# Decoder layer: cross-attention outputs by batch in a ring of five PSUM banks

## What was changed

The value products of a batch (16 heads) are issued in one step by `cross_outputs`, into a place in the ring; the ring takes in the bank that was theirs and has five banks. The exponentials E32 go from four slots of one stage to two buffers of one batch. Group three (index 2) does its cross-attention a step later (`X_STEP`). The second score product of a step stands ahead of projection and late items. On SyncE the maximum rows are issued first in a step, and the key rows of the groups 2 and 3 a step sooner; on GpSimd the split of QT comes ahead of the softmax product. The statistics of the second norm come earlier in VectorE's steps below F0 = 33. The memset of the value bank is gone, and the warm-up products use another bank. `px_full` now counts batches.

```diff
--- before.py
+++ after.py
@@ -52,14 +52,13 @@
 Y_STEP = lambda g: UG * g + UG - 1 + PV_LAG
 PJ_STEP = lambda p: UB * p + UB - 1 + PV_LAG
 Q_STEP = lambda g: Y_STEP(g) + (0 if g == NG - 1 else 1)
-X_STEP = lambda g: Y_STEP(g) + (7 if g in (0, NG - 1) else 6)
+X_STEP = lambda g: Y_STEP(g) + (7,6,7,7)[g]
 SX_AT = (0, 0, 1, 2, 2, 3, 3, 4)
 ST_AT = lambda g: (5, 5, 6, 6, 7, 7, 8, 8) if g in (0, NG - 1) else (5, 5, 6, 6, 7, 8, 9, 9)
 SX_STEP = lambda x: X_STEP(x // UG) + SX_AT[x % UG]
 MX_STEP = lambda b: SX_STEP(UB * b + UB - 1) + 1
 ST_STEP = lambda m: X_STEP(m // UG) + ST_AT(m // UG)[m % UG]
-PX_STEP = lambda m: ST_STEP(m) + 2
-PXS_STEP = lambda b: PX_STEP(UB * b + UB - 1)
+PXS_STEP = lambda b: ST_STEP(UB * b + UB - 1) + 2
 X2_STEP = lambda b: PXS_STEP(b) + 3
 RT_STEP = lambda g: X2_STEP(GB * g + 1) + 1
 XV_STEP = lambda g: UG * g + Y_STEP(0) + 3
@@ -129,10 +128,12 @@
         out += [("pt", n - PT_LAG)] if 0 <= n - PT_LAG < NU else []
         out += setup_items(n)
         out += [("st", m) for m in range(NU) if ST_STEP(m) == n]
+        out += [("px", b) for b in range(B) if PXS_STEP(b) == n]
+        out += [("sx", x) for x in xs[1:]]
         out += [("pj", p) for p in range(2 * NG) if PJ_STEP(p) == n]
         out += late_items(n)
-        out += [("sx", x) for x in xs[1:]]
         out += [("dn", n - F0 - 1)] if 0 <= n - F0 - 1 < NF else []
+        out += [("dn", NF)] if n - F0 == NF else []
     return out
 
 
@@ -191,7 +192,7 @@
         KP = at("KP", 36, [P, 2, H, GP], BF16)
         XHAT = at("XHAT", 52, [P, B, D])
         XTF = at("XTF", 56, [D, NTOK])
-        E32 = at("E32", 52, [P, 4, HU * P])
+        E32 = [at("E32a", 52, [P, UB, HU * P]), at("E32b", 76, [P, UB, HU * P])]
 
         OT = at("OT", 60, [P, 2, UB * P])
         XV = at("XV", 67.5, [P, B, H, VC])
@@ -277,16 +278,17 @@
 
         bank = [stack.enter_context(nc.psum_tensor(f"bank{i}", [P, 512], F32)) for i in range(8)]
 
-        S_BANK, PX_BANK = (2, 3, 6), 5
+        S_BANK = (2, 3, 6)
         EXPERT = S_BANK
         g_bank = lambda f: bank[EXPERT[2 * f % 3]]
         u_bank = lambda f: bank[EXPERT[(2 * f + 1) % 3]]
-        SHARED = (0, 1, 4, 7)
+        SHARED = (0, 1, 4, 5, 7)
+        RING = len(SHARED)
 
         order = bank_order()
         place = {item: i for i, item in enumerate(order)}
         assert len(place) == len(order)
-        shared = lambda kind, i: bank[SHARED[place[kind, i] % 4]]
+        shared = lambda kind, i: bank[SHARED[place[kind, i] % RING]]
 
         dram = lambda name, shape, dt: nc.dram_tensor(name, shape, dt, kind="Internal").ap()
 
@@ -302,7 +304,7 @@
             exp_done sum_recip p_norm v_full v_done pt_full pt_done pv_full o_done pj_full y_added var_y rstd_y x_normed
             kt_done qt_full qh_done q_read qt_done rows_ready rows_out fixed_rows
             sx_full maxx_done mt_full mxh_done mxr_done mt_done st_full e32_done px_full
-            px_zero px_read ot_full num_done var_ready rstd_ready x2_normed x2t_full x2h_done x2l_done rw_split
+            px_read ot_full num_done var_ready rstd_ready x2_normed x2t_full x2h_done x2l_done rw_split
             router_full router_read route_exp weights_ready vparts_ready wh_done wl_done wd_in
             g_full u_full tanh_done gated hu_done dn_full y_read y_acc last_var last_rstd out_ready stored""".split()
         s = {n: sem(n) for n in names}
@@ -323,7 +325,7 @@
             if kind == "t":
                 return s["ks_done" if i % 2 else "qs_done"], i // 2 + 1
             name = {"xt": "xtf_done", "v": "v_done", "pt": "pt_done", "o": "o_done", "pj": "y_added",
-                    "qt": "q_read", "sx": "maxx_done", "st": "e32_done", "ot": "num_done", "mx": "mxr_done", "x2t": "x2l_done",
+                    "qt": "q_read", "sx": "maxx_done", "st": "e32_done", "px": "px_read", "ot": "num_done", "mx": "mxr_done", "x2t": "x2l_done",
                     "rt": "router_read", "dn": "y_read"}[kind]
             return s[name], i + 1
 
@@ -400,25 +402,25 @@
             for n in range(STEPS):
                 if n == 9:
                     fixed_rows()
+                for b in range(B):
+                    if MX_STEP(b) == n:
+
+                        sp.wait_ge(s["mt_done"], b + 1)
+                        c = slice(b % GB * P, (b % GB + 1) * P)
+                        for p in range(PARTS):
+                            sp.dma_start(QP[KMAX + p:KMAX + p + 1, b // GB % 2, :, c], MXT[0:H, b % 2, p, :]).then_inc(m_in[b], 16)
                 for g in range(NG):
                     if Q_STEP(g) + 2 == n:
                         queries_in(g)
                 for g in range(NG):
                     if KT_STEP(g) + 1 == n:
                         keys_out(g)
-                    if (10 + 2 * g if g < 2 else UG * g + 12) == n:
+                    if (10 + 2 * g if g < 2 else UG * g + 11) == n:
                         keys_in(g)
                 if n == 4:
                     for done, count in (("wql_done", 1), ("wkl_done", 1), ("wqk_low", 4)):
                         sp.wait_ge(s[done], count)
                     sp.dma_start(WD[:, :, :, :], down_w).then_inc(s["wd_in"], 16)
-                for b in range(B):
-                    if MX_STEP(b) == n:
-
-                        sp.wait_ge(s["mt_done"], b + 1)
-                        c = slice(b % GB * P, (b % GB + 1) * P)
-                        for p in range(PARTS):
-                            sp.dma_start(QP[KMAX + p:KMAX + p + 1, b // GB % 2, :, c], MXT[0:H, b % 2, p, :]).then_inc(m_in[b], 16)
                 for g in range(NG):
                     if Q_STEP(g) + 1 == n:
                         queries(g)
@@ -505,6 +507,12 @@
                         pool.wait_ge(s["mxr_done"], b + 1)
                         link(g.tensor_copy(MXT[:, b % 2, 1, :], MR[:, :]))
                         g.tensor_tensor(MXT[:, b % 2, 2, :], MR[:, :], MXT[:, b % 2, 1, :], ALU.subtract).then_inc(s["mt_done"], 1)
+                for grp in range(NG):
+                    if Q_STEP(grp) + 1 == n:
+
+                        pool.wait_ge(s["q_read"], grp + 1)
+                        link(g.tensor_copy(QT[:, 1, :], QR[:, :]))
+                        g.tensor_tensor(QT[:, 2, :], QR[:, :], QT[:, 1, :], ALU.subtract).then_inc(s["qt_done"], 1)
                 if n < NU:
 
                     pool.wait_ge(s["sum_recip"], n + 1)
@@ -522,12 +530,6 @@
                     bs = slice(GB * grp, GB * grp + GB)
                     g.tensor_tensor(Z[:, bs, :], WY[:, f % 2, :].rearrange("t (b h) -> t b h", b=GB),
                                     (Z if e else X2)[:, bs, :], ALU.add).then_inc(s["y_acc"], 1)
-                for grp in range(NG):
-                    if Q_STEP(grp) + 1 == n:
-
-                        pool.wait_ge(s["q_read"], grp + 1)
-                        link(g.tensor_copy(QT[:, 1, :], QR[:, :]))
-                        g.tensor_tensor(QT[:, 2, :], QR[:, :], QT[:, 1, :], ALU.subtract).then_inc(s["qt_done"], 1)
                 for grp in range(NG):
                     if KT_STEP(grp) == n:
 
@@ -674,9 +676,10 @@
                     if ST_STEP(m) == n:
 
                         act.wait_ge(s["st_full"], m + 1)
-                        if m >= 4:
-                            act.wait_ge(s["px_full"], m - 3)
-                        a.activation(E32[:, m % 4, :], shared("st", m)[:, :], ACT.Exp).then_inc(s["e32_done"], 1)
+                        b, u = divmod(m, UB)
+                        if b >= 2:
+                            act.wait_ge(s["px_full"], b - 1)
+                        a.activation(E32[b % 2][:, u, :], shared("st", m)[:, :], ACT.Exp).then_inc(s["e32_done"], 1)
                 for kind, i in late_items(n):
                     if kind == "qt":
                         act.wait_ge(s["qt_full"], i + 1)
@@ -692,12 +695,12 @@
                 for b in range(B):
                     if PXS_STEP(b) == n:
 
-                        act.wait_ge(s["px_full"], UB * b + UB)
+                        act.wait_ge(s["px_full"], b + 1)
                         if b >= 2:
                             act.wait_ge(s["ot_full"], b - 1)
                         if b == 0:
                             act.wait_ge(k_out[NG - 1], 16 * PARTS)
-                        a.activation(OT[:, b % 2, :], bank[PX_BANK][:, :], ACT.Copy).then_inc(s["px_read"], 1)
+                        a.activation(OT[:, b % 2, :], shared("px", b)[:, :], ACT.Copy).then_inc(s["px_read"], 1)
                 for w in range(NW):
                     if W_STEP(w) == n:
                         act.wait_ge(raw_in[w // 4], 16)
@@ -909,9 +912,21 @@
                     v.tensor_copy(PTs[:, k % 4, :], shared("pt", k)[:, :]).then_inc(s["pt_done"], 1)
                 if n < F0:
                     small_items(n)
+                for b in range(B):
+                    if PXS_STEP(b) + 1 == n and n < F0:
+
+                        dve.wait_ge(s["num_done"], b + 1)
```

(61 more changed lines are left out.)

## What the kernel has to compute

```python
x = _layernorm(x + _L0_attn_ref(x, ln_gamma, ln_beta, Wq, Wk, Wv, Wo))   # norm, then 16 heads of 64
x = _layernorm(x + _L0_xattn_ref(ctx_2048, x, b, itok))                  # 16 heads of 8, keys masked by length
x = _layernorm(x + _L0_ffn_ref(x, router_w, gate_w, up_w, down_w))       # 8 experts, top 2

# self-attention, per batch: q, k, v = x @ W; softmax(q k^T / 8) v; @ Wo
# cross-attention
k_mem, v_mem = jnp.split(memory, 2, axis=2)
logits = jnp.einsum('bhqd,bhkd->bhqk', Q * dh ** (-0.5), Kh) + b
logits = logits + MASK_VALUE * (1.0 - valid)[:, None, None, :]
out = jnp.einsum('bhqk,bhkd->bhqd', jax.nn.softmax(logits, axis=-1), Vh)
# experts
for e in range(E):
    w_e = jnp.sum(topk_prob * (topk_idx == e), axis=-1)
    out = out + w_e[:, None] * ((jax.nn.silu(flat @ gate_w[e].T) * (flat @ up_w[e].T)) @ down_w[e].T)
```

## Where the time went without the edit

| | |
|---|---|
| time, median of 3 runs (lowest to highest) | 247.05 us (246.85 to 247.2) |
| profiled execution: time / span | 247.48 us / 245.7 us |
| TensorE busy / weight loads | 225.0 us (92%) / 203.0 us |
| VectorE, ScalarE, GpSimd busy | 180.9 us (74%), 135.5 us (55%), 109.7 us (45%) |
| TensorE busy in 100 to 120, 120 to 130, 130 to 140 us | 18.76 of 20, 6.68 of 10, 9.04 of 10 us |
| granted TensorE clock | 1.00 up to 220 us |

### Profiler output for the unedited kernel

The page is one execution under the profiler, slowest core; times in us unless marked ns, Lnnn a source line. Parts: engine busy times, 40 slices in busy tenths (PEclk is TensorE's granted clock), DMA queues, the critical chain, the costliest instruction groups (busy, mean ns, idle before and its releaser), DMA issues.

```text
span 245.7 us, 6467 instructions
## 1 busy us (share of the span) xinstructions
PE 225.0 (92%) x2360; PEld 203.0 (83%) x2360; DVE 180.9 (74%) x473; ACT 135.5 (55%) x467; POOL 109.7 (45%) x160
## 2 busy tenths in 40 slices
PE   6889999999989899998778998999999999999991
PEld 6778888989979788887567887998898988999991
DVE  2488777797677976666984798865899567868864
ACT  3479467667565576781555432564544665444550
POOL 2566598557935375323453012441134322422433
PEclk9999999999999999999999999999999999999997
DMA  5994020368620033040033030330000000000000
GB/s 152 337 424 201 26 74 22 98 138 249 150 68 3 0 102 98 4 93 9 1 94 104 3 95 9 102 100 0 3 3 25 5 0 3 1 24 0 0 25 23
DMA packets 17704, 17.61 MB, mean 72 GB/s; under 512 B 3262, under 2 KB 16072, under 8 KB 16712
## 3 DMA queue, kind: packets, MB, share of 16 engines
q1 hardware_dynamic: 16808, 16.66, 23.0%
q10 hardware_dynamic: 864, 0.53, 0.9%
HBM read 11.69 MB, written 5.25 MB: 69 GB/s over the span
## 4 chain that ended last, share of the span: by engine, by line
PE 52%; DVE 16%; DMA 14%; SPq 4%; issue 4%; POOL 4%; ACT 3%; POOLq 0%; ACTq 0%; DVEq 0%
PE bank L1272 9%; PE bank L1027 6%; PE bank L1028 6%; PE bank L1029 5%; DMA q_rows<-QT 5%; PE bank L1033 4%; DMA QP<-q_rows 4%; PE bank L1077 4%; PE bank L1116 4%; DMA QP<-MXT 3%; SPq L421 3%; PE bank L1249 3%; PE bank L1103 3%; DVE NMX L826 2%; ACT EX L653 2%
## 5 line engine op out<-in xcount | busy, mean ns | idle before, releaser
L653 ACT ACTIVATE EX<-bank,NMX 128x128 f32<-128x128 f32 x128 | 45.7, 369 | 39.0 <-DVE NMX L848 39.0
L512 POOL TENSOR_TENSOR EX<-EX,RCP 128x512 f32<-128x512 f32 x32 | 33.4, 1043 | 35.4 <-DVE RCP L948 35.2
L631 ACT ACTIVATE SG<-bank 128x512 f32<-128x512 f32 x32 | 19.1, 597 | 37.4 <-PE bank L1029 37.3
L1272 PE MATMUL bank<-WD,HT 128*128 128x128 f32 x256 | 35.1, 280 | 0.6 <-DVE HT L902 0.3
L523 POOL TENSOR_TENSOR Z<-WY,Z 128x256 f32<-128x256 f32 x27 | 19.7, 729 | 34.0 <-ACT WY L646 34.0
L874 DVE SCALAR_TENSOR_TENSOR SG<-SG,bank 128x512 f32<-128x512 f32 x32 | 21.9, 683 | 15.9 <-ACT SG L631 15.8
L1272 PEld LDWEIGHTS bank<-WD,HT 128*128 128x128 f32 x256 | 31.2, 191 | 1.9 <-issue 1.2
L909 DVE COPY PTs<-bank 128x512 f32<-128x512 f32 x32 | 22.0, 688 | 12.8 <-PE bank L1033 12.8
L826 DVE TENSOR_REDUCE NMX<-bank 128x4 f32<-128x512 f32 x32 | 21.8, 682 | 6.7 <-PE bank L1158 6.6
L653 ACT ACTIVATION_READ_ACCUMULATOR EX<-bank,NMX 128x1 f32 x128 | 26.5, 207 | 0.0
L679 ACT ACTIVATE E<-bank 128x512 f32<-128x512 f32 x32 | 17.5, 593 | 13.0 <-PE bank L1232 12.9
(11 more groups left out here) (160 smaller groups left out, 594.6 us busy)
## 6 DMA issues: line engine op xcount, KB each, us to landing
k_rows<-KT SPq DMA_DIRECT2D x12, 192.0 KB, 4.0
KP<-k_rows SPq DMA_DIRECT2D x4, 576.0 KB
q_rows<-QT SPq DMA_DIRECT2D x12, 192.0 KB, 2.5
QP<-q_rows SPq DMA_DIRECT2D x4, 576.0 KB
RAWG<-in_L_ffn_gate_w SPq DMA_DIRECT2D x1, 1024.0 KB, 8.3
RAWU<-in_L_ffn_up_w SPq DMA_DIRECT2D x1, 1024.0 KB, 10.8
WD<-in_L_ffn_down_w SPq DMA_DIRECT2D x1, 1024.0 KB, 10.4
WV<-in_L_attn_Wv SPq DMA_DIRECT2D x1, 512.0 KB, 7.2
```

The lines of the kernel that those rows point to most:

```text
L512: g.tensor_tensor(e, e, RCP[:, n % 4, :, None].broadcast_to([P, HU, P]), ALU.mult).then_inc(s["p_norm"], 1)
L653: ins = a.activation(EX[:, n % 3, j * P:(j + 1) * P], bank[S_BANK[n % 3]][:, j * P:(j + 1) * P], ACT.Exp, bias=NMX[:, n % 4, j:j + 1], acc ...
L1272: ins = mm(to[:, h2 * D:(h2 + 1) * D], HT[:, f % 2, i, h2 * P:(h2 + 1) * P], WD[:, e, i, :], start=i == 0, stop=i == 1)
```

## Timing with the edit

Change in run time: -2.7%.

| | before | changed |
|---|---|---|
| time, median of 6 runs each, side by side | 247.25 us | 240.05 us |
| lowest to highest | 246.85 to 250.6 us | 239.21 to 242.06 us |
| ratio, 95% interval | | 0.9725 (0.9677 to 0.9774) |
| profiled execution: time / span | 247.48 / 245.7 us | 239.21 / 237.4 us |

The profiled execution is the fastest of the six of the changed kernel, so the two traces differ by 8.3 us of span where the medians differ by 7.2 us.

The account below looks back on a forecast made before the run. TensorE, busy 92% of the span, was taken to bound the kernel. Waits of 3.8 us won, less 1.3 us coming back elsewhere, left 2.5 us: 247.05 - 2.5 = 244.5 us, range 242.5 to 246.7.

Parts of the forecast that it names:

- Direction: Whole kernel: predicted to become faster, with chance 0.83; slower 0.10, within 0.2% 0.07.
- Only TensorE's idle time can move: TensorE: nearly all its work stays the same, value products at 10.4 us included; up to 7.5 us of waits could go.
- Bank waits behind the copies of VT and O: TensorE's two waits for ring banks, 1.0 + 0.8 us: the fifth bank removes them, counted as 1.8 us.
- Maximum rows: TensorE's 1.2 us wait for the maxima rows: issued earlier on SyncE and asked for later, 0.6 us counted as won.
- Query rows: TensorE's 1.2 us wait for these rows: their split on GpSimd precedes the softmax product, 0.6 us counted as won.
- The wait for X: TensorE's 3.3 us ahead of a transpose: a score product and a lump of values fill the time, 0.8 us won.
- Giving back 1.3 us to new waits: Waits returning elsewhere, through VectorE and group three's late normalised rows ahead of the experts: one lump, 1.3 us, taken back.
- VectorE's chain: VectorE, 74% busy: its chain from softmax to transposed copy sets the pace once TensorE waits less; part of 1.3 us.
- The strongest way to a slower kernel: Lumps delay gating inputs in half the batches and group three's experts wait: 4 x 1.0 us against 2 us, 249 us.

## Review

### Why the prediction was wrong

The main cause of the gain of 7.2 us (247.25 to 240.05) is the moved orders, not the fifth bank. With the orders alone in the old kernel it took 242.8 us, 4.5 us less; with the banks and the batches alone it took 245.44 us, 1.8 us less. The orders bring data to TensorE before it asks, and put products that are ready ahead of those that wait. The banks and batches do something else: they make the products follow each other more densely. Where they come on top of the orders, the kernel goes from 242.8 to 240.05 us. In the traces of the kernel before, of the one with the orders alone and of the changed one, TensorE's clock stays at its upper level up to the start of the last expert, 31, so they compare cleanly. From the start of self-attention's stage 9 to that of expert 31, the gaps without a product last 9.6, 4.9 and 5.0 us, and the rest lasts 160.5, 160.5 and 156.8 us.

- Direction: right. TensorE's idle time could be won, and 4.6 us of it was.
- "Only TensorE's idle time can move": this is the step that failed. The prediction left the value products of the cross-attention at 10.4 us, 1.3 us for a batch in one lump, and put nothing into its sum for denser products. They took 1.06 us for a batch, 8.5 us busy in all, and 3.7 of the 8.3 us by which expert 31 starts sooner came from denser products. With the batches alone the kernel took 245.77 us beside 247.28 us before. The values came in 18 lumps before, 14 of them already half a batch, and not in four for each batch; they come in 8 now. Of the 3.7 us, 1.4 us are won in the values and 0.9 us in the products ahead of their lumps; the cause of the other 1.4 us is open. The Trainium skill, in TensorE: Matmul & The Clock Gate, section "Step-by-step: what each phase is for", says that the draining of one matmul overlaps the filling of the next, so that a stream costs less for each product than single ones. The traces agree that longer streams are cheaper: 8, 16 and 32 records in one lump took 0.41, 0.62 and 1.06 us. That it is this overlap which a change from one kind of product to another costs is not shown.
- Bank waits behind the copies of VT and O, counted as 1.8 us: mis-sized. They were 1.0 + 0.6 us after, so 0.2 us was won. The wait for VT is for a copy that stands behind a stage's exponentials on ScalarE, and a ring one deeper moved the wait to the next product. The bank waits that did go were others, 0.4 us ahead of a key product (the fifth bank) and 1.0 us ahead of a transposition (the score products' new place).
- Maximum rows, counted as 0.6 us: all 1.2 us went. Query rows, counted as 0.6 us: right, 1.2 became 0.6. The wait for X, the normalised rows, counted as 0.8 us: 1.6 us went, from 3.3 to 1.7.
- Giving back 1.3 us to new waits: mis-sized. Behind the start of stage 9 the new ones are 0.5 us ahead of the experts that read group three's rows, and 0.4 us ahead of a projection. The 0.9 us added ahead of score products before stage 9 do not delay it. The prediction's reason, that VectorE's chain sets the pace, is neither shown nor ruled out: VectorE's share of the chain of waits rose from 16% to 19%, and 1.7 us of waits for X are left.
- Left out altogether: the clock. Idle stretches can be followed by a stretch at the lower level. With banks and batches alone, TensorE waited 2.0 us for the maximum rows and then ran at a granted clock of 0.5 for some 3.5 us, and what it had gained by then, 1.4 us, was gone one expert later. In the profiled execution of the full change no such stretch occurs before the last product.
- The strongest way to a slower kernel, lumps that hold up the gating: not seen. With the batches alone the kernel was faster by 1.5 us.

How much of the 7.2 us is due to the clock over many executions stays open. The mean granted clock of the timed executions was 0.990 to 0.996 with the full change and 0.988 to 0.996 in 15 runs of the kernel before, with medians of 0.995 and 0.993, so it tells the two apart at most a little. Within the full change it shows: the two executions at 0.990 took 241.52 and 242.06 us, the four at 0.994 to 0.996 took 239.21 to 240.46 us.

### What to carry to other kernels

On an engine that is busy 92% of the time, look both at its waits and at how often its work starts afresh: sixteen small products in one place cost less here than the same sixteen in two or three places (1.06 us against 0.62 us for each half). Give the head of a queue to what starts a transfer that another engine waits for, and place ready work ahead of work that has to wait. Deepening a ring helps only where the bank is free one place sooner; where the wait is for a late copy, it moves to the next product. Read two traces against each other by the start of the same product in both, since a list of waits misses what denser products win.

### What the runs showed of the hardware

TensorE's granted clock fell from 1.0 to 0.5 (2.4 to 1.2 GHz) in the middle of kernels that keep it over 90% busy, five times in four of the eight traces. Once this followed 2.0 us without a product and once 1.6 us. Three times it followed a wait of 0.6 to 0.8 us for O and one of 1.0 us for VT within 2.2 us: with the batches alone, with group three a step sooner, and with the score products moved alone. A projection that otherwise takes 2.0 us then took 3.60, 3.17 and 3.36 us. The other five traces, those of the kernel before and of the changed one among them, have the same pair of waits and stayed at 1.0 behind it, so the pair does not decide it. The Trainium skill, in TensorE: Matmul & The Clock Gate, section "What's actually happening", describes a gate that halves the clock by how busy the array was recently; the traces agree with the two levels and with idleness ahead of each drop.
